# First normalisation and projection of a graph network: centring on ScalarE, scaling after the product, and a final sum taken chunk by chunk

## The diff under test

The statistics of the rows are taken right after the first key work of VectorE, while TensorE still sums for the keys. ScalarE subtracts the mean alone (`center`); TensorE turns and projects the centred rows in chunks of 4 blocks through two pairs of PSUM banks, and ScalarE takes both out (`take_turned`, `take_h1`). The factor 1/sqrt(var+eps) is multiplied into `dinv` and applied to the projected rows of 128 values, no longer to the rows of 256. The split is shared: ScalarE casts, VectorE subtracts. The list of units (`TDI`) is made before the windows' comparisons, the gathers of units signal by group, and four small loads are issued by ScalarE. At the end, the lower rows are added chunk by chunk, one chunk ahead of the higher rows. Left out below: places and names of buffers and semaphores, counts of shared semaphores, and constants made by GpSimd.

```diff
@@ -547,17 +548,12 @@
                 sp.dma_start(dst_sb[0:more, 1, :], src_d[P * UE:(P + more) * UE].rearrange("(p e) -> p e", e=UE)).then_inc(edges_in, 16)
                 rest = E - (P + more) * UE
                 sp.dma_start(dst_sb[more:more + 1, 1, 0:rest], src_d[E - rest:E].rearrange("(p e) -> p e", p=1)).then_inc(edges_in, 16)
-            last = a["dst"][0:(UT - 1) * UE].rearrange("(t e) -> t e", e=UE)[:, UE - 1:UE]
-            sp.dma_start(EP2[1:P, 0:1], last[0:P - 1, :], allow_slow_non_contiguous=True).then_inc(edges_in, 16)
-            sp.dma_start(EP2[0:UT - P, 1:2], last[P - 1:UT - 1, :], allow_slow_non_contiguous=True).then_inc(edges_in, 16)
             for g in range(NG):
                 if g < NG - 1:
                     sp.dma_start(XL[:, g * GB:(g + 1) * GB, :], a["x"][g * GB * P:(g + 1) * GB * P, :].rearrange("(b p) d -> p b d", p=P)).then_inc(x_in[g], 16)
                 else:
                     sp.dma_start(XL[:, g * GB:NB - 1, :], a["x"][g * GB * P:(NB - 1) * P, :].rearrange("(b p) d -> p b d", p=P)).then_inc(x_in[g], 16)
                     sp.dma_start(XL[0:TAIL, NB - 1, :], a["x"][(NB - 1) * P:N, :]).then_inc(x_in[g], 16)
-            sp.dma_start(W1[:, :, :], a["L0_gnn_W1"].rearrange("(k p) n -> p k n", p=P)).then_inc(w_in, 16)
-            sp.dma_start(b1bc[:, :], a["L0_gnn_b1"].partition_broadcast(P)).then_inc(w_in, 16)
             sp.wait_ge(edges_in, 16 * 8)
             sp.dma_start(units[0:P, :], DI2[:, 0, :]).then_inc(units_out, 16)
             sp.dma_start(units[P:UT, :], DI2[0:UT - P, 1, :]).then_inc(units_out, 16)
@@ -692,7 +688,7 @@
             pool.wait_ge(units_ready, 2)
             for b in range(NB):
                 pool.indirect_dma_start(ROWS[:, b, :], None, units[:, :],
-                                        bass.IndirectOffsetOnAxis(ap=TDI[:, b:b + 1], axis=0)).then_inc(rows_in, 16)
+                                        bass.IndirectOffsetOnAxis(ap=TDI[:, b:b + 1], axis=0)).then_inc(row_in[b // GB], 16)
 
             pool.iota(TID[:, 0, :], [[P, EC]], base=0, channel_multiplier=1).then_inc(gat_consts, 1)
             pool.iota(TID[:, 1, :], [[P, EC]], base=-1, channel_multiplier=1).then_inc(gat_consts, 1)
...
@@ -799,26 +793,58 @@
                 act.wait_ge(var_ready, count)
                 act.activation(rstd[:, :], mv[:, :, 1], ACT.Sqrt, bias=eps[:, 0:1]).then_inc(std_ready, 1)
                 for g in range(NG):
-                    act.wait_ge(tr_ready, n * NG + g + 1)
+                    act.wait_ge(tr_ready, len(CH) + g + 1)
                     for k in range(2):
                         ins = act.activation(XT[:, k, g * GB * P:(g + 1) * GB * P], flat[:, k * GB * P:(k + 1) * GB * P], ACT.Copy,
                                              **(dict(accum_out=msum[:, k, g:g + 1]) if sums else {}))
                         ins.then_inc(xt_ready, 1)
 
+            act.wait_ge(pads, 5)
+            last = a["dst"][0:(UT - 1) * UE].rearrange("(t e) -> t e", e=UE)[:, UE - 1:UE]
+            act.dma_start(EP2[1:P, 0:1], last[0:P - 1, :], allow_slow_non_contiguous=True).then_inc(edges_in, 16)
+            act.dma_start(EP2[0:UT - P, 1:2], last[P - 1:UT - 1, :], allow_slow_non_contiguous=True).then_inc(edges_in, 16)
+            act.dma_start(W1[:, :, :], a["L0_gnn_W1"].rearrange("(k p) n -> p k n", p=P)).then_inc(w_in, 16)
+            act.dma_start(b1bc[:, :], a["L0_gnn_b1"].partition_broadcast(P)).then_inc(w_in, 16)
             act.wait_ge(consts, CONSTS)
             act.wait_ge(var_ready, 1)
+
+            def center(c):
+                for b in range(C0[c], C0[c] + CH[c]):
+                    ins = act.activation(XL[:, b, :], XL[:, b, :], ACT.Identity, bias=lowL[:, b:b + 1])
+                ins.then_inc(ln_ready, 1)
+
+            def take_turned(c):
+                act.wait_ge(tr_ready, c + 1)
+                for k in range(2):
+                    act.activation(XTL[:, k, C0[c] * P:(C0[c] + CH[c]) * P], ps[:, c % 2 * 2 + k, 0:CH[c] * P], ACT.Copy).then_inc(xt_ready, 1)
+
+            def take_h1(c):
+                act.wait_ge(h1_ps, c + 1)
+                act.activation(H1[:, C0[c]:C0[c] + CH[c], :], ps[:, 4 + c % 2, 0:CH[c] * P].rearrange("p (b n) -> p b n", n=HID), ACT.Copy).then_inc(h1_taken, 1)
+
+            center(0)
+            center(1)
+            for c in range(len(CH)):
+                take_turned(c)
+                if c + 2 < len(CH):
+                    center(c + 2)
+                if c:
+                    take_h1(c - 1)
+            take_h1(len(CH) - 1)
             act.activation(rstdL[:, :], mvL[:, :, 1], ACT.Sqrt, bias=eps[:, 0:1]).then_inc(std_ready, 1)
-            for g in range(NG):
-                act.wait_ge(tr_ready, g + 1)
-                for k in range(2):
-                    act.activation(XTL[:, k, g * GB * P:(g + 1) * GB * P], flat[:, k * GB * P:(k + 1) * GB * P], ACT.Copy).then_inc(xt_ready, 1)
-            for g in range(NG):
-                act.wait_ge(h1_ps, g + 1)
-                act.activation(H1[:, g * GB:(g + 1) * GB, :], flat[:, 2048:2048 + GB * P].rearrange("p (b n) -> p b n", b=GB), ACT.Copy).then_inc(h1_taken, 1)
             act.wait_ge(deg_ready, 2)
             act.activation(dinv[:, :], dinv[:, :], ACT.Sqrt, bias=one[:, 0:1]).then_inc(root_ready, 1)
 
+            def cast(part, g):
+                gs = slice(g * GB, (g + 1) * GB)
+                act.wait_ge(scaled, part * NG + g + 1)
+                act.activation(HS[0][:, gs, part, :], H1[:, gs, :], ACT.Copy).then_inc(parts, 1)
+
+            for part in range(3):
+                for g in range(NG):
+                    cast(part, g)
             act.wait_ge(deg_ready, 3)
+
             def window_pair(bank, to):
                 return (adj[:, to:to + ABLK] if isinstance(to, int) else adj[:, bass.ds(to, ABLK)]).rearrange("p (h v) -> p h v", h=NB)[:, :, 0:2 * WIN].rearrange("p h (w v) -> p h w v", w=2),                     flat[:, bass.ds(bank, 1024)].rearrange("p (w n) -> p w n", w=2)[:, :, 0:KW].rearrange("p w (h v) -> p h w v", h=NB)
...
@@ -1022,11 +1047,12 @@
             pe.wait_ge(units_ready, 1)
             for b in range(NB):
                 for c in range(2):
-                    pe.matmul(ps[:, 6, b:b + 1], CMPD[:, c, b * P:(b + 1) * P], ones1[:, 0:1], start=(c == 0), stop=(c == 1))
+                    ins = pe.matmul(ps[:, 6, b:b + 1], CMPD[:, c, b * P:(b + 1) * P], ones1[:, 0:1], start=(c == 0), stop=(c == 1))
+            ins.then_inc(units_ps, 1)
+            pe.wait_ge(units_ready, 3)
             for v in range(VB):
                 for c in range(2):
-                    ins = pe.matmul(ps[:, 6, 32 + v:33 + v], CMPV[:, c, v * P:(v + 1) * P], ones1[:, 0:1], start=(c == 0), stop=(c == 1))
-            ins.then_inc(units_ps, 1)
+                    pe.matmul(ps[:, 5, 32 + v:33 + v], CMPV[:, c, v * P:(v + 1) * P], ones1[:, 0:1], start=(c == 0), stop=(c == 1))
             for j, rows_of in enumerate((SF2, DF2)):
                 for h in range(2):
                     for c in range(2):
@@ -1035,32 +1061,38 @@
                 ins = pe.matmul(ps[:, 4, 0:WK], tc2[:, c:c + 1].broadcast_to([P, P]), S2[:, c, :], start=(c == 0), stop=(c == 1))
             ins.then_inc(units_ps, 1)
 
-            pe.wait_ge(units_ready, 3)
-            for g in range(NG):
-                pe.wait_ge(ln_ready, g + 1)
-                if g:
-                    pe.wait_ge(xt_ready, 2 * g)
+            def turn_inputs(c):
+                pe.wait_ge(ln_ready, c + 1)
+                if c >= 2:
+                    pe.wait_ge(xt_ready, 2 * c - 2)
                 for k in range(2):
-                    for b in range(GB):
-                        c = (k * GB + b) * P
-                        ins = pe.transpose(flat[:, c:c + P], XL[:, g * GB + b, k * P:(k + 1) * P], ident[:, :])
+                    for b in range(CH[c]):
+                        ins = pe.transpose(ps[:, c % 2 * 2 + k, b * P:(b + 1) * P], XL[:, C0[c] + b, k * P:(k + 1) * P], ident[:, :])
                 ins.then_inc(tr_ready, 1)
-            pe.wait_ge(w_in, 32)
-            for g in range(NG):
-                pe.wait_ge(xt_ready, 2 * g + 2)
-                if g:
-                    pe.wait_ge(h1_taken, g)
-                for b in range(GB):
+
+            def project_inputs(c):
+                pe.wait_ge(xt_ready, 2 * c + 2)
+                if c >= 2:
+                    pe.wait_ge(h1_taken, c - 1)
+                for b in range(CH[c]):
                     for k in range(2):
-                        ins = pe.matmul(flat[:, 2048 + b * P:2048 + (b + 1) * P], XTL[:, k, (g * GB + b) * P:(g * GB + b + 1) * P], W1[:, k, :],
+                        ins = pe.matmul(ps[:, 4 + c % 2, b * P:(b + 1) * P], XTL[:, k, (C0[c] + b) * P:(C0[c] + b + 1) * P], W1[:, k, :],
                                         start=(k == 0), stop=(k == 1))
                 ins.then_inc(h1_ps, 1)
+
+            pe.wait_ge(units_ready, 4)
+            pe.wait_ge(w_in, 32)
```

(134 more changed lines are left out.)

## The program it belongs to

```python
x = x + _L0_gnn_ref(_layernorm(x), W1, b1, W2, b2, edge_index)   # change: its first part
x = x + _L0_ffn_ref(_layernorm(x)[None], ...)[0]
x = x + _L1_gnn_ref(_layernorm(x), edge_index, ...)
x = x + _L1_ffn_ref(_layernorm(x)[None], ...)[0]                 # change: the last sum of it

def _layernorm(x, axis=-1, eps=1e-05):
    m = jnp.mean(x, axis=axis, keepdims=True)
    v = jnp.var(x, axis=axis, keepdims=True)
    return (x - m) / jnp.sqrt(v + eps)

def gcn_conv(x, W, b, src, dst, num_nodes):      # used twice in _L0_gnn_ref
    h = x @ W
    s, d = concatenate([src, loop]), concatenate([dst, loop])
    deg = segment_sum(ones, d)
    dinv = where(deg > 0, rsqrt(deg), 0.0)
    return segment_sum(h[s] * (dinv[s] * dinv[d])[:, None], d) + b

# _L1_ffn_ref: out = sum over the two chosen experts of weight * expert(x)
```

## Where the time went without the edit

| | |
|---|---|
| median of 3 runs | 2020.26 us (2018.94 to 2025.12) |
| the profiled execution, its time | 2014.68 us |
| the profiled execution, its span | 2013.0 us |
| mean granted TensorE clock | 0.847 |
| busy: PE, DVE, ACT, POOL | 1490.0, 1024.4, 565.0, 678.9 us |

### One profiled run, no edit

One profiled execution on the slowest core, in us unless ns is written; L12 is line 12 of the kernel. 1 busy time (PEld: TensorE's weight loads), 2 busy tenths in 40 slices (PEclk: granted clock), 3 DMA queues, 4 the chain that ended last, 5 costly groups with the idle time before them and its releaser, 6 DMA issues.

```text
span 2013.0 us, 26813 instructions
## 1 busy us (share of the span) xinstructions
PE 1490.0 (74%) x7684; PEld 984.7 (49%) x7685; DVE 1024.4 (51%) x2014; ACT 565.0 (28%) x1271; POOL 678.9 (34%) x809
## 2 busy tenths in 40 slices
PE   2449999999999789994256666766669773799851
PEld 1424444466665556673123333433335653699851
DVE  5699999655224654344224444444447397122114
ACT  0226666400000223331123333322235160223210
POOL 5100000133343000014756666666664200422342
PEclk8679999999999889997567787787879685899985
DMA  8100000000200010002333333333330013566643
GB/s 251 57 0 0 0 0 0 0 1 1 70 9 1 7 55 12 11 22 69 109 85 89 94 93 89 93 94 94 93 90 20 21 43 107 184 214 210 199 155 110
DMA packets 93699, 143.64 MB, mean 71 GB/s; under 512 B 14412, under 2 KB 61419, under 8 KB 93460
## 3 DMA queue, kind: packets, MB, share of 16 engines
q0 software_dynamic: 26432, 70.50, 12.4%
q1 hardware_dynamic: 51924, 42.38, 6.6%
q10 hardware_dynamic: 15232, 29.36, 4.3%
HBM read 116.56 MB, written 25.64 MB: 71 GB/s over the span
## 4 chain that ended last, share of the span: by engine, by line
PE 62%; another core or an unknown queue 11%; DVE 9%; issue 9%; ACT 5%; POOL 2%; DMA 1%; ACTq 1%; SPq 0%; POOLq 0%; DVEq 0%
PE ps L1139 10%; PE ps L1285 10%; PE ps L1081 8%; PE ps L1403 5%; PE ps L1417 5%; PE ps L1191 4%; PE ps L1085 3%; PE ps L1205 3%; PE ps L1290 3%; ACT mem L920 2%; POOL mem L756 2%; PE ps L1224 1%; PE ps L1330 1%; PE ps L1108 1%
## 5 line engine op out<-in xcount | busy, mean ns | idle before, releaser
L756 POOL DMA_INDIRECT mem<-table,mem x391 | 373.4, 955 | 199.4 <-issue 103.3
L1285 PE MATMUL ps<-mem 128*128 x832 | 326.2, 489 | 6.2 <-issue 1.6
L723 POOL TENSOR_SCALAR mem<-mem 128x128 f32<-128x128 f32 x156 | 105.4, 690 | 487.4 <-ACT mem L839 322.5
L1290 PE MATMUL ps<-mem 128*128 128x264 bf16 x416 | 135.9, 327 | 173.8 <-ACT mem L920 95.7
L920 ACT ACTIVATE mem<-ps x416 | 162.5, 391 | 346.1 <-PE ps L1285 143.0
L1081 PE MATMUL ps<-mem 128*128 128x400 bf16 x816 | 207.9, 337 | 42.5 <-DVE mem L1584 27.0
L1139 PE MATMUL ps<-mem 128*128 128x384 bf16 x1300 | 226.5, 330 | 4.3 <-DMA mem<-L_gnn_b_dram 3.6
L837 ACT ACTIVATE mem<-ps x204 | 170.8, 837 | 109.7 <-PE ps L1081 76.5
L1584 DVE TENSOR_TENSOR mem<-mem 128x1600 bf16<-128x1600 f16 x204 | 201.0, 985 | 0.0
L1285 PEld LDWEIGHTS ps<-mem 128*128 128x128 f32 x832 | 156.1, 233 | 76.4 <-issue 59.7
L1139 PEld LDWEIGHTS ps<-mem 128*128 128x128 bf16 x1300 | 127.2, 99 | 90.8 <-issue 4.4
(11 more groups left out here) (431 smaller groups left out, 2035.1 us busy)
## 6 DMA issues: line engine op xcount, KB each, us to landing
mem<-L_ffn_W_dram ACTq DMA_DIRECT2D x56, 512.0 KB
ys<-mem SPq DMA_DIRECT2D x1, 7168.0 KB
ys<-mem SPq DMA_DIRECT2D x56, 128.0 KB
mem<-table,mem POOLq DMA_INDIRECT x395
mem<-x_dram SPq DMA_DIRECT2D x8, 640.0 KB, 6.9
mem<-L_ffn_W_dram SPq DMA_DIRECT2D x4, 1024.0 KB, 7.1
table<-mem SPq DMA_DIRECT2D x6, 528.0 KB
xn_d<-mem SPq DMA_DIRECT2D x6, 512.0 KB, 2.9
```

Of the source, the lines that this page charges most:

```text
L756: pool.indirect_dma_start(ring[:, t % RING, :], None, table3[:, :], bass.IndirectOffsetOnAxis(ap=IDX[:, t:t + 1], axis=0)).then_inc(row_in ...
L1285: pe.matmul(flat[:, bass.ds(bank, ROW)], OH[:, q % 2, s, :], ringW[:, bass.ds(slot, ROW)], start=False, stop=False, skip_group_check=True) ...
L1290: pe.matmul(flat[:, bass.ds(clear, ROW)], zeroG[:, 0:P], zeroG[:, :], start=True, stop=False, skip_group_check=True)
```

## Expected

The prediction took the end to be set by the chain into the adjacency loop and, later, by the drain: 2020.3 - 45 - 6.5 = 1968.8 us, stated as 1968, 8 times in 10 between 1956 and 1983.

## On the chip

The edit saved 1.6% of the run time.

| | median us | lowest to highest |
|---|---|---|
| before | 2018.76 | 2015.74 to 2025.12 |
| after | 1986.24 | 1982.98 to 1990.43 |
| ratio | 0.9835 | 95% interval 0.9819 to 0.9851 |

A forecast was written before the change was run, and what follows sets the result against it.

The forecast's parts named there:

- the drain: End of kernel: GpSimd's last gathers start near 1983.3, not 1989.99, behind two chunks of lower rows; end 6.5 us earlier.
- Scaling and splitting: Front, before the adjacency loop: 15 of VectorE's 30 passes remain, ScalarE's 15 casts beside them; 12.5 instead of 25.1 us.
- The root and the merged factor: Front, behind the count: degree, root and merged factor add 4 us, reaching 70 us.
- Turning and projecting: Front, TensorE: 25.7 us of work, started at about 39 beside the keys, ends at 61 to 76, about when counting does.
- The statistics did fill the wait for TensorE's sums: Front, VectorE: statistics, 8.3 us before the change, were to fill the wait for TensorE's key sums.
- The way to a slower kernel: Whole kernel: TensorE granted 0.81, not 0.847, without idle stretches; 68 us more work, 2036 us; slower given 0.02.
- the term of 45 us for the loop's start: Front: VectorE starts the adjacency loop at 84 us instead of 129.32, with 1.5 us for hand-offs, saving 45 us.
- so the keys still end near 50 us: Front, VectorE: with statistics filling the wait for TensorE's key sums, keys end near 50 us, before the change 50.0.
- not near 66: Front, VectorE: counting follows the keys directly and ends near 66 us.
- 14.5 for 18: Front, count's end to loop: 4 us degree, root and factor, 12.5 split, 1.5 hand-offs; from 66 to 84 us.
- turn rows from about 39: Front, TensorE: turning and projecting start at about 39 us, beside the keys and overlapped with ScalarE.

## Looking back

### Why the change gave 32 us and not 51

**The main cause of the gain.** The loop that builds the adjacency starts on VectorE at 105.3 us and not at 129.3, and the drain, from the last expert tile's addition to the end, is 26.5 us long and not 33.7: 24.0 + 7.2 = 31.2 us of the 32.3 by which the spans of the two profiled executions differ. All of the front's gain arises behind the count of edges. Scaling and splitting take 11.0 us and not 25.1, since ScalarE does the casts (14.0 us). Between count and scaling lie 3.4 us and not 14.5, since the projections are already done when the count ends (11.1 us). The count itself starts 1.2 us later than before (75.65 for 74.49): what taking the statistics and the normalisation out of VectorE's path gave ahead of it, two waits of 21.0 and 4.0 us took back. With the last sum put back into its old order the kernel took 0.9884 of the time before, against 0.9835 for the whole change (each with an interval of 0.002 either way, from two sessions), and its drain was 33.3 us again. So the drain's part is shown by an experiment of its own; the front's part is read from the two traces.

**What was right.** The forecast gave the drain 6.5 us; it was 7.2, since GpSimd's last gathers wait for two chunks of lower rows (3.25 us) and not for all 25 blocks (9.97 us). Scaling and splitting were forecast at 12.5 us and took 11.0 (94.30 to 105.34), from 25.1. The root and the merged factor were forecast at 4 us and took 3.4 (90.89 to 94.30). Turning and projecting were forecast at 22 to 37 us and took 19.4 (64.35 to 83.7), beside the keys and the count as said. The statistics did fill the wait for TensorE's sums (24.99 to 33.26), but this gained nothing: with them put back behind the keys, and all else as changed, the loop started at 102.3 us, 3.0 us earlier than in the whole change. The way to a slower kernel, a clock of 0.81 once TensorE's idle stretches are gone, did not come: it was 0.854.

**The step that failed is the term of 45 us for the loop's start, in the sentence "so the keys still end near 50 us".** The forecast took it that VectorE reads TensorE's sums as soon as they are complete. The keys ended at 75.5, and the term measured 24.0. The count ended at 90.9 and not near 66, 25 us late; from there on all was 3.5 us shorter than forecast (14.5 for 18), which leaves the miss of 21. VectorE was ready at 39.8 us, TensorE's key sums had been complete since 35.2, and VectorE's first reader of them started at 60.8. A further 4.0 us lay between the last aggregate and the negated mean, where VectorE waits only for itself. TensorE stood still as well, from 35.2 to 64.35 where the forecast had it turn rows from about 39, since turning reuses the banks that VectorE had not read.

**The cause of the 21 us is GpSimd's unbroken run of 25 indirect gathers, into the midst of which VectorE's wait fell once the statistics stood in front of it.** With the gathers released only after VectorE had read the sums, VectorE waited 0.62 us. With the gathers started as early as in the change, but with GpSimd waiting for the landing of every five, it waited 0.68 us and the kernel took 0.9793 of the time before. In both, no gather was being issued while VectorE waited. With the statistics back behind the keys, and the gathers untouched, the release was 3.0 us late. Everything else that was tried left a wait of 20 us and more at the same place: the large clearing transfer put off (21.65 us, at 104 for 356 GB/s), sixty more instructions ahead of the place (21.62), a plain copy as first reader (20.97), and two signals for the fifty of the statistics (21.60). Twelve small operations put ahead of the wait ran, ever more slowly, and the wait behind them still ended at 61.4. In the change itself and in each kernel with the long stall VectorE went on 3.3 to 3.6 us after GpSimd's last small operation behind the gathers.

**Where the rest of the 21 us goes when the stall is taken away.** The loop then started at 94.6 (groups of five) or 95.5 (gathers released later), 10 to 11 us earlier than in the change and not 21: both remedies make the last gather issue at 74 to 75 us where it issued at 55.5, and the count of edges, which needs them, ended at 80.2 and 81.0 and not near 66. Of the miss about half is thus got back, and the other half is the price of these two remedies. An order that has neither was not tried.

**What stays open.** How a run of gathers holds back another engine's released wait isn't shown, nor why it is 21 us with the statistics ahead and 3 without. The statistics may count only by when VectorE enters its wait, which was not tried apart from them. With the statistics behind the keys, VectorE entered its wait at 24.4, just ahead of the first gather (24.66), and it ended 14.4 us after that gather. In the change the wait of VectorE for itself, 4.0 us long, ended 14.4 us after the first gather too (39.58 and 25.21), and the next wait, entered in the middle of the run, lasted until the run was over. In the kernel before, VectorE entered its wait at 27.45, again just ahead of the first gather (27.91), and it ended without delay 7.1 us after that gather. Not every engine was held: in the change ScalarE began its next work 0.6 us after VectorE's negated mean was done at 39.76, in the middle of the run.

```profile
40.35 1.28 ACT L813 ACT_TABLE_LOAD   x1 [40.35 <-DVE mem L1536]
```

One more observation narrows it: in the kernel before, in that with the statistics behind the keys, and in that with the gathers released later, a full unbroken run of gathers went on while VectorE had work, single gathers beside it stretched from 0.95 us to 2.6, 1.8 and 2.2 us at most, and no long stall came at the front. The Trainium skill ("SBUF — State Buffer", section "Who interferes with whom") says that VectorE and GpSimd share a port pair, which one of them, when both need it, holds for a whole instruction. The stretched gathers agree with that. A wait of 21 us across 13 gathers of 0.95 us with 0.30 us between them is longer than one instruction's hold, so that rule does not give the 21 us.

**What the forecast could have seen.** The trace before had the sign at the other end of the kernel, where gathers also run unbroken (1949.25 to 1969.0): a VectorE copy out of PSUM stood 14.22 us with no engine named as the one it waited for. TensorE's last matmul for it had ended at 1955.5, and no statistics ran ahead of it. That this is the same effect was not tested.

```profile
1971.19 0.42 DVE L2057 COPY mem<-ps 128x256 f32<-128x256 f32 x1 [14.22 <-remote]
```

### What to carry to other kernels

Read idle time whose releaser the profile can't name ("remote") beside GpSimd's timeline: where a long run of indirect gathers is being issued, VectorE, once it goes into a wait there, may not come out until the run is over, though what it waits for has long been done. Work moved so that VectorE meets its wait inside such a run should be priced with that. The first remedy to try is to break the run with a wait for the landing of its first gathers, so that VectorE's wait falls into the pause: groups of five, two lines of code, took the kernel here from 0.9835 to 0.9793 of the time before (intervals 0.9819 to 0.9851 and 0.9765 to 0.9821). Then look at who needs the last gather, since every pause comes back there.

### What the runs showed of the hardware that was not expected

- VectorE stood 21.0 us in a wait (20.97 to 21.65 in variants) for work of TensorE that had ended 4.5 us before it got there, while GpSimd issued gathers back to back (0.95 us each, 0.30 us between). VectorE's wait for its own last instruction took 4.0 us there, and no idle time is shown before the same instruction where the run was broken or came later.
- Small instructions of VectorE without any wait were slowed too: of twelve memsets seven ran within 0.11 us, from 39.69 on, and the other five took until 44.5 us.
- ScalarE was not held like this in the same run of gathers: it began 0.6 us after what it waited for was done.
